# Two reorderings in an attention pipeline, and the last stage's first three chunks issued inside the inverse transform

## The diff under test

In stage a, TensorE's projection (`WO`) comes ahead of the four pixel transposes, and ScalarE's `Square` into `SQ[1]` comes ahead of the `Relu` into `Y0`. In stage f, the centre and variance matmuls and the scale of chunks 0 to 2 are issued inside the last loop of stage e, at the steps that the three tuples name; their PSUM banks become 6 and 7. The two border memsets come after the first add instead of after the last.

```diff
 # a_pe
+            if at:
+                pe.wait_ge(s_attn_copied, im * NCH + k - 2)
+                pe.matmul(bank(BANK_SUM), WO[:, :], OS, start=True, stop=True).then_inc(s_attn_projected, 1)
             if nt:
                 pe.wait_ge(s_normed3, im * NCH + k - 5)
 ...
                     i = pe.transpose(bank(BANK_VAR, W, r * W), XT[:, r * W:(r + 1) * W], IDN)
                 i.then_inc(s_transposed, 1)
-            if at:
-                pe.wait_ge(s_attn_copied, im * NCH + k - 2)
-                pe.matmul(bank(BANK_SUM), WO[:, :], OS, start=True, stop=True).then_inc(s_attn_projected, 1)
 # a_act
+            if ff:
+                act.wait_ge(s_ffn2_centred, im * NCH + k - 3)
+                act.activation(SQ[1], bank(BANK_FFN), ACT.Square, bias=vec_of("f2c")).then_inc(s_square2, 1)
             if at:
                 act.wait_ge(s_attn_residual, im * NCH + k - 2)
                 act.activation(Y0, bank(BANK_SUM), ACT.Relu).then_inc(s_attn_relu, 1)
-            if ff:
-                act.wait_ge(s_ffn2_centred, im * NCH + k - 3)
-                act.activation(SQ[1], bank(BANK_FFN), ACT.Square, bias=vec_of("f2c")).then_inc(s_square2, 1)
 # e_pe, end of the loop over k
+                for stage, ready in ((centre4, CENTRED_AT), (variance4, VARIANCE_AT)):
+                    if k in ready:
+                        stage(pe, im, ready.index(k))
+        CENTRED_AT, VARIANCE_AT, SCALED_AT = (3, 8, 13), (4, 9, 14), (7, 12, 15)
 # e_dve, in the loop over k, after the add
+                if k == 0:
+                    dve.memset(xpv[:, 0:H + 2:H + 1, :], 0.0).then_inc(s_image_borders_zeroed, 1)
+                    dve.memset(xpv[:, 1:H + 1, 0:XPW:XPW - 1], 0.0).then_inc(s_image_borders_zeroed, 1)
+                if k in SCALED_AT:
+                    n = SCALED_AT.index(k)
+                    scale4(dve, im, n, n, 0)
 # stage f: the three operations as functions, called for chunks from NEARLY on
+        BANK_CEN4, BANK_VAR4 = 6, 7
+        NEARLY = 3
+        def centre4(pe, im, k):
+            pe.wait_ge(s_x2_done, im * NCH + k + 1)
+            if later(k):
+                pe.wait_ge(s_scaled4, im * NCH + k)
+            pe.matmul(bank(BANK_CEN4), CEN, XC[:, bass.ds(k * CH, CH)], start=True, stop=True).then_inc(s_centred4, 1)
+        def variance4(pe, im, k):
+            pe.wait_ge(s_square4, im * NCH + k + 1)
+            pe.matmul(bank(BANK_VAR4), ONE, SQE, start=True, stop=True).then_inc(s_var4, 1)
+        def scale4(dve, im, k, u, rnd):
+            dve.wait_ge(s_rstd4, im * NCH + k + 1)
 ...
+            dve.scalar_tensor_tensor(out=XNE[u % 2], in0=bank(BANK_CEN4), scalar=vec_of("n2g"), in1=RSE, op0=ALU.mult,
+                                     op1=ALU.mult).then_inc(s_scaled4, 1)
 # f_pe, f_dve
-                norm = not isinstance(k, int) or k < NCH
+                norm = not isinstance(k, int) or NEARLY <= k < NCH
 # f_act
-                    act.activation(SQE, bank(0), ACT.Square).then_inc(s_square4, 1)
+                    act.activation(SQE, bank(BANK_CEN4), ACT.Square).then_inc(s_square4, 1)
```

More of the change, by code:

```diff
@@ L1091, in e_dve @@
                                   ALU.add).then_inc(s_x2_done, 1)
-            dve.memset(xpv[:, 0:H + 2:H + 1, :], 0.0).then_inc(s_image_borders_zeroed, 1)
-            dve.memset(xpv[:, 1:H + 1, 0:XPW:XPW - 1], 0.0).then_inc(s_image_borders_zeroed, 1)
+                if k == 0:
[16 more added lines that the diff above has]
+            dve.wait_ge(s_rstd4, im * NCH + k + 1)
+            if later(k, 2):
+                r = rnd - 1 if u < 2 else rnd
+                dve.wait_ge(s_rows_moved[(u - 2) % 4], (im * (NCH // 4) + r + 1) * 64)
+            dve.scalar_tensor_tensor(out=XNE[u % 2], in0=bank(BANK_CEN4), scalar=vec_of("n2g"), in1=RSE, op0=ALU.mult,
+                                     op1=ALU.mult).then_inc(s_scaled4, 1)
         def convs(k):
@@ L1133, in step @@
                     pe.wait_ge(s_x2_done, (im + 1) * NCH)
-                    if later(k):
-                        pe.wait_ge(s_scaled4, im * NCH + k)
-                    pe.matmul(bank(0), CEN, XC[:, bass.ds(k * CH, CH)], start=True, stop=True).then_inc(s_centred4, 1)
+                    centre4(pe, im, k)
                 for m, y in first:
@@ L1139, in step @@
                 if norm:
-                    pe.wait_ge(s_square4, im * NCH + k + 1)
-                    pe.matmul(bank(1), ONE, SQE, start=True, stop=True).then_inc(s_var4, 1)
+                    variance4(pe, im, k)
                 for m, y in second:
@@ L1204, in step @@
                     act.wait_ge(s_var4, im * NCH + k + 1)
-                    act.activation(RSE, bank(1), ACT.Ln, bias=vec_of("eps")).then_inc(s_ln4, 1)
+                    act.activation(RSE, bank(BANK_VAR4), ACT.Ln, bias=vec_of("eps")).then_inc(s_ln4, 1)
                     act.wait_ge(s_ln4, im * NCH + k + 1)
@@ L1250, in step @@
                 if norm:
[L1251 to L1256, removed]
+                    scale4(dve, im, k, u, rnd)
                 for m, y in second:
```

## The computation

```python
# layer 0, attention over the 8 heads of one pixel, then a feed-forward part
xn   = layernorm(x); Q, K, V = xn @ Wq, xn @ Wk, xn @ Wv
a    = softmax(Q K^T / sqrt(8)) V            # 8 x 8 for each pixel
y    = relu(xn + a @ W_O)
y    = relu(y @ ffn1 + b1) @ ffn2 + b2
x    = relu(layernorm(y) + x)
# layer 1, filters in frequency space, then a convolution part
f    = rfft2(layernorm(x))
f    = filtered(abs(f), angle(f))            # softmax-weighted 3x3 neighbourhoods
x    = x + irfft2(f)
xn2  = layernorm(x)
y    = hardswish(dwconv3(conv1x1(xn2, ffn1_w)))
out  = x + conv1x1(y * squeeze_excite(y), ffn2_w) + ffn2_b
```

## Where the time went without the edit

| what | value |
|---|---|
| median of 3 runs | 26648.38 us (26640.81 to 26661.99) |
| profiled execution | 26636.11 us, span 26634.2 us |
| granted TensorE clock, mean | 0.916 |
| busy share: TensorE, VectorE, ScalarE, GpSimd | 84%, 70%, 60%, 58% |
| chain that ended last: TensorE, VectorE, ScalarE | 39%, 23%, 15% |
| chain: issue, DMA, the sync engine's queue | 10%, 5%, 4% |

### One profiled run, no edit

One profiled execution on the slowest core, in us unless ns is written; L12 is line 12 of the kernel. 1 busy time (PEld: TensorE's weight loads), 2 busy tenths in 40 slices (PEclk: granted clock), 3 DMA queues, 4 the chain that ended last, 5 costly groups with the idle time before them and its releaser, 6 DMA issues.

```text
span 26634.2 us, 417659 instructions
## 1 busy us (share of the span) xinstructions
PE 22485.3 (84%) x126340; PEld 17192.7 (65%) x126340; DVE 18672.2 (70%) x22541; ACT 16109.8 (60%) x31745; POOL 15424.3 (58%) x7633
## 2 busy tenths in 40 slices
PE   7888888888888888888888888888888888888888
PEld 6566665666656666566665666656666566666666
DVE  7667676676766767667676676766767667676676
ACT  6565665656656566565665656656566565665655
POOL 5565565655656555565555555555555556555565
PEclk9999999999999999999999999999999999999999
DMA  1111111111111111111111111111111111101111
GB/s 21 37 26 37 24 25 37 26 37 24 25 37 26 37 24 25 37 26 37 24 25 37 26 37 24 25 37 26 37 24 25 36 26 37 29 22 36 26 37 31
DMA packets 952915, 796.01 MB, mean 30 GB/s; under 512 B 70450, under 2 KB 861138, under 8 KB 951604
## 3 DMA queue, kind: packets, MB, share of 16 engines
q1 hardware_dynamic: 951668, 780.04, 13.2%
HBM read 138.57 MB, written 134.22 MB: 10 GB/s over the span
## 4 chain that ended last, share of the span: by engine, by line
PE 39%; DVE 23%; ACT 15%; issue 10%; DMA 5%; SPq 4%; DVEq 2%; POOL 2%; ACTq 0%; POOLq 0%
DVE arena L953 5%; DVE parts L947 5%; DMA arena<-arena 4%; PE ps L369 3%; PE ps L337 3%; SPq L1320 3%; PE ps L1117 3%; PE ps L384 2%; DVE ps L500 2%; PE ps L420 2%; PE ps L621 2%; PE ps L1030 2%; PE ps L1032 2%; PE ps L1164 2%; ACT arena L427 2%
## 5 line engine op out<-in xcount | busy, mean ns | idle before, releaser
L993 POOL TENSOR_TENSOR arena<-arena 128x1152 f32<-128x1152 f32 x2080 | 5635.1, 2743 | 554.4 <-ACT arena L981 527.2
L1293 POOL TENSOR_TENSOR parts<-arena,vectors 64x520 fp32r<-64x520 f32 x2048 | 2917.6, 1425 | 4117.5 <-ACT parts L1178 4038.2
L581 POOL TENSOR_TENSOR arena<-arena 128x1024 f32<-128x1024 f32 x2048 | 3972.2, 1975 | 144.0 <-DVE arena L533 144.0
L569 POOL TENSOR_TENSOR arena<-arena 128x1024 f32<-128x1024 f32 x1024 | 2397.0, 2363 | 2382.7 <-ACT arena L447 2122.4
L981 ACT ACTIVATE arena<-ps 128x512 f32<-128x512 f32 (+1 forms) x6240 | 2773.6, 527 | 1644.7 <-DVE arena L953 1273.2
L947 DVE TENSOR_REDUCE parts<-ps 128x128 fp32r<-128x1152 f32 x2080 | 2842.5, 1367 | 376.4 <-PE ps L913 373.1
L913 PE MATMUL ps<-parts 128*128 128x128 f32 x18720 | 2765.3, 293 | 311.6 <-ACT parts L963 298.4
L953 DVE TENSOR_REDUCE arena<-arena 128x128 f32<-128x1152 f32 x2080 | 2835.6, 1363 | 1.0
L1117 PE MATMUL ps<-parts,w_conv 128*128 128x512 f32 x9216 | 2760.2, 445 | 10.8 <-DVE parts L1238 10.8
L913 PEld LDWEIGHTS ps<-parts 128*128 128x128 f32 x18720 | 2487.4, 199 | 342.0 <-ACT parts L963 301.1
L929 PE MATMUL ps<-tables,arena 128*128 128x128 f32 x18720 | 2417.1, 275 | 77.9 <-POOL arena L993 77.9
(11 more groups left out here) (172 smaller groups left out, 48911.5 us busy)
## 6 DMA issues: line engine op xcount, KB each, us to landing
arena<-arena SPq DMA_DIRECT2D x2048, 128.0 KB, 2.5
x_chan<-x_dram SPq DMA_DIRECT2D x512, 256.0 KB, 4.3
out_dram<-x_chan SPq DMA_DIRECT2D x512, 256.0 KB, 3.9
arena<-arena SPq DMA_DIRECT2D x384, 152.0 KB
arena<-arena SPq DMA_DIRECT2D x128, 384.0 KB, 8.4
arena<-arena SPq DMA_DIRECT2D x384, 108.0 KB, 2.6
arena<-arena SPq DMA_DIRECT2D x64, 512.0 KB, 5.1
arena<-arena SPq DMA_DIRECT2D x64, 480.0 KB, 7.1
```

The source lines that it names most:

```text
L569: pool.tensor_tensor(pr[:, QK_DVE + r], qs[:, r].unsqueeze(3).broadcast_to(shape), kf[:, QK_DVE + r].unsqueeze(2).broadcast_to(shape), ALU ...
L581: pool.tensor_tensor(pv[:, r], pb[:, r].unsqueeze(4).broadcast_to(shape), v[:, r].unsqueeze(2).broadcast_to(shape), ALU.mult).then_inc(s_p ...
L993: pool.tensor_tensor(d, e, win, ALU.mult).then_inc(s_filt_products, 1)
L1293: pool.tensor_tensor(lay3(XW2[mu % 2], XPW)[part_], x_rows, vec_of("unit")[part_].unsqueeze(2).broadcast_to([C, 4, XPW]), ALU.mult).then_i ...
```

## A guess before measuring

It took the chain of waits, through the attention steps and from the inverse transform to the last stage, as the bound: 26648 - 225 - 300 = 26123, taken as 26130 us, between 26010 and 26290.

## On the chip

The kernel now needs 2.5% less time.

The kernel takes 25981.1 us (25970.46 to 26001.89) against 26649.64 us before: a ratio of 0.975, 95% interval 0.9733 to 0.9767. The profiled execution took 26001.89 us, with a span of 25999.8 us.

What follows compares the result with a forecast made beforehand.

Steps and rivals of the forecast that it cites:

- The attention steps: Attention stage: square ahead of relu, projection ahead of transposes; 0.5 us per step x 14 x 32 images = 225 us saved.
- 0.2 us of delay: Attention step: the projection put first delays the transposes, and so the pixel copy, by an estimated 0.2 us.
- The 0.7 us: Attention step on ScalarE: the square directly follows the pixel copy instead of the relu, starting 0.7 us sooner.
- The transform into the last stage: Inverse transform to convolutions: second chunk leaves ScalarE after the thirteenth of sixteen steps, 9.4 us sooner; x 32 = 300 us.
- The slower case: Inverse transform: inserted waits hold TensorE's and VectorE's in-order queues, six matmul pairs only lengthen it; about 26865 us, chance 0.02.

## Review

### Why the prediction missed: the attention term was mis-sized

The forecast was 26130 us, between 26010 and 26290; measured were 25981.1 us, 149 us less. The direction held, and so did the two places at which the time goes. The step that failed is the term of the attention stage. It was priced by how much sooner one ScalarE instruction could start, not by TensorE's idle time, and it was 128 us too small.

**The attention steps: 225 us forecast, 353 us measured.** The forecast followed ScalarE: with the square ahead of the relu it would start 0.7 us sooner, less 0.2 us because the projection delays the transposes and so the pixel copy, hence 0.5 us per step, 14 steps and 32 images. With the two moves in the attention stage alone the kernel took 26294.3 us instead of 26647.8: 353.5/(14 x 32) = 0.79 us for each such step. Both numbers of the term were off.

- Of the 0.2 us of delay, which no row showed, at most 0.05 came. With the projection alone moved ahead of the transposes, the pixel copy starts 0.66 us after the start of ScalarE's own instruction before it (8463.09, 8463.75); before the change it was 0.61 us (8502.53, 8503.14). That instruction lasts 0.71 us in both. The estimate charged a delay to an engine that was busy with something else.
- The 0.7 us were taken from the end of one ScalarE instruction to the start of another, but the next one starts before the last has ended: the square starts 0.85 us after the start of a copy that lasts 1.07 us. Counted from the copy's start, the square is 0.9 us sooner (1.75 - 0.85), more than the 0.82 us that TensorE had to gain. On the overlap, the Trainium skill, page "ScalarE: Activation LUTs", section "What ACT_TABLE_LOAD costs", states that back-to-back ACTIVATEs overlap by about 93 ns. The trace agrees in kind: 0.13 us between the square and the relu (8320.61 + 0.67 against 8321.15), and 0.22 us behind the pixel copy, which is more than that figure.

**What the size should have been read from.** TensorE's idle time in a step. Before, TensorE waited twice in each steady step, for ScalarE both times: 0.54 us ahead of the transposes (L400) and 0.28 us ahead of the variance matmul (L420), 0.82 us of 14.87.

```profile
8502.11 0.66 PE L400 MATMUL ps<-tables,arena 128*128 128x128 f32 x4 [0.54 <-ACT arena L467]
...
8505.62 1.13 PE L420 MATMUL ps<-arena,tables 128*128 128x512 f32 x2 [0.28 <-ACT arena L484]
```

After, it waits nowhere in such a step, the chain of a step is TensorE's matmuls alone, and the step takes 14.04 us. 14.04 + 0.82 = 14.86 gives the step before, so the gain is the whole idle time of the engine that becomes the limit. The forecast said that the projection fills the first gap, but gave that no gain of its own. With its own count of steps, 0.82 x 14 x 32 = 367 us, close to the 353 measured. The Trainium skill, page "Perfetto Trace Analysis", section "Optimization Strategy", gives that order of work: find the gaps on the engine at issue and what each waits for. The trace agrees, with gaps of 0.54 and 0.28 us for a gain of 0.84.

**Why both moves were needed.** With the projection alone moved, the first gap went but the second grew to 0.52 us, for the square still stood behind the relu: 14.55 us per step, 123 us in all. With the square alone moved, the second gap went and the 0.54 us stayed: 14.54 us per step, 137 us in all. Together 353 us, where the values apart sum to 260 us. The projection's move is worth less alone because part of its gap reappears ahead of the variance matmul, and the square's move is worth more once the projection has moved.

**The transform into the last stage: 300 us forecast, 316 us measured.** The forecast let chunk 1, whose move releases the convolutions, leave ScalarE 18.9 us after the loop's first matmul instead of 28.3 (its terms, 13 x 0.91 + 4 + 1 + 2.2, add up to 19.0); it left after 18.5. With this part alone the kernel took 26331.6 us instead of 26647.8. The shift of 9.9 us per image survived unchanged through the convolution stage (122.2 us before, 122.3 after), as the forecast had it. That chunk 2 counts for nothing is shown: with only chunks 0 and 1 taken in, the time was 25971.2 us beside 25986.6 with three on the same chip, and the way to the first row copy 23.53 us beside 23.54. That it is chunk 1 and not chunk 0 is read from the chain, where the first row copy follows chunk 1's bias and move; no run took in chunk 0 alone. The two border memsets and the PSUM banks changed along with this part and were not tried apart; in the image shown, the memsets are on the chain neither before nor after.

**The slower case**, that the inserted waits only lengthen the transform, did not come. The loop did become longer by the six matmul pairs and their waits (21.6 us instead of 14.56, from 8765.54 to 8787.18), but nothing on the chain waited for its end: the chain leaves the loop at chunk 1's scale, after the thirteenth of sixteen adds.

**The main cause**, then: of 668.5 us, 353 us are TensorE's idle time in the attention steps, which only both reorderings together remove, and 316 us the earlier normalisation of the first two chunks. The two sum to 669 us.

### What to carry to other kernels

In a software pipeline whose loop runs through several engines, take the ceiling of a reordering from the waits in one steady step of the engine that would become the limit, all of them together, and then check that the other engines' orders let every one go; one wait taken away alone can partly reappear at the next, as 0.24 of 0.54 us did here. Charge a delay to an instruction only if its engine would have been free. When work is moved ahead across a stage boundary, ask which single item releases the next stage: the rest of what is moved may be worth nothing.

### What the runs showed of the hardware

Matmul pairs that stood alone between waits took about twice as long here as pairs amid other matmuls. Between the transform's last loop and the first convolution the same 143 matmul records were busy for 26.22 us at a mean granted clock of 0.77 before, and for 21.57 us at 0.93 after. Before, the first centre pair took 1.13 us right behind the transform's matmuls, at a granted clock of 1.00 (2.4 GHz). The next, after TensorE had done only one other pair and then idled for 2.32 us, took 2.05 us at a granted clock of 0.50 (1.2 GHz), and the variance pair behind it 2.08 us. The centre and variance pairs of chunk 1, first before, then after:

```profile
9003.89 2.05 PE L1136 MATMUL ps<-x_chan,tables 128*128 128x512 f32 x2 [2.32 <-DVE arena L1255]
...
9006.62 2.08 PE L1141 MATMUL ps<-arena,tables 128*128 128x512 f32 x2 [0.69 <-ACT arena L1191]
```

```profile
8776.26 1.10 PE L1112 MATMUL ps<-x_chan,tables 128*128 128x512 f32 x2 [0.64 <-DVE arena L1123]
...
8778.08 1.08 PE L1116 MATMUL ps<-arena,tables 128*128 128x512 f32 x2
```

Inside the transform, where the granted clock was 1.00, the centre pairs took 1.02 to 1.10 us. The 2.04 us appear only at chunk 3, after an idle time of 5.01 us and at a granted clock of 0.50. By chunk 1's rows, an estimated 1.95 of the 9.9 us go with the clock (2.05 - 1.10 and 2.08 - 1.08), and the rest with the order.
